# Cross attention: the order of turning probabilities and weighing values on TensorE, and of the matching two copies on ScalarE

**Trace summary.** How to read it: one execution, slowest core, us unless ns; L and a number is a source line. 1 busy time by engine, 2 the same in 40 slices (tenths; PEclk the granted TensorE clock), 3 DMA queues, 4 the chain that set the end, 5 groups by cost and what they waited for, 6 DMA issues and landing times. The chain is left out here.

```text
span 2946.8 us, 61334 instructions
## 1 busy us (share of the span) xinstructions
PE 2793.5 (95%) x23617; PEld 1987.4 (67%) x23617; DVE 2522.0 (86%) x4174; ACT 1558.7 (53%) x3741; POOL 1404.5 (48%) x1537
## 2 busy tenths in 40 slices
PE   7999999999589999999999999998899999999998
PEld 5777777776355555555555555554788888888887
DVE  7888888887599999999999999996887887887886
ACT  6787777777244545454454545454344343443443
POOL 2443444443267777777777777776022221222222
PEclk9999999999799999999999999999999999999999
DMA  3111111110111111111111111115978788887882
GB/s 116 48 36 52 52 36 48 56 32 25 45 44 46 49 48 45 49 48 48 44 46 48 35 48 45 45 36 162 229 184 200 177 198 189 187 199 173 201 201 64
DMA packets 111266, 267.57 MB, mean 91 GB/s; under 512 B 18176, under 2 KB 63872, under 8 KB 94592
## 3 DMA queue, kind: packets, MB, share of 16 engines
q1 hardware_dynamic: 110976, 263.66, 35.3%
HBM read 211.16 MB, written 35.65 MB: 84 GB/s over the span
## 5 line engine op out<-in xcount | busy, mean ns | idle before, releaser
L111 PE MATMUL b_shared<-expert_weights,b_srcT 128*128 128x512 f16 (+1 forms) x3264 | 740.6, 376 | 40.8 <-DVE b_mixed L1104 27.1
L111 PE MATMUL c_acc<-output_weights,c_scaled 128*128 128x256 f16 x4096 | 680.1, 273 | 0.0
L111 PEld LDWEIGHTS b_shared<-expert_weights,b_srcT 128*128 128x128 f16 x3264 | 305.5, 98 | 396.6 <-DVE b_mixed L1104 47.6
L111 PE MATMUL c_acc<-expert_weights,c_scaled 128*128 128x256 f16 x2048 | 560.3, 274 | 4.7 <-DVE c_scaled L1656 4.7
L1768 ACT CAST c_scaled<-c_gated 128x1024 f16<-128x1024 f32 x256 | 259.1, 1012 | 500.3 <-DVE c_gated L1649 287.2
L1261 ACT ACTIVATE b_probs<-b_pair,b_neg_max 128x256 f32<-128x256 f32 x512 | 239.8, 478 | 481.2 <-DVE b_neg_max L1111 481.2
L317 POOL TENSOR_SCALAR a_probs<-a_probs,a_inv_sum 128x256 f32<-128x256 f32 x512 | 256.4, 519 | 438.5 <-DVE a_inv_sum L380 438.5
L937 POOL TENSOR_TENSOR b_partial<-b_mixed 128x512 f32<-128x512 f32 x256 | 351.2, 1372 | 196.3 <-DVE b_mixed L1104 187.5
L111 PEld LDWEIGHTS c_acc<-output_weights,c_scaled 128*128 128x128 f16 x4096 | 402.1, 98 | 49.5 <-issue 0.5
L1656 DVE TENSOR_TENSOR c_scaled<-c_gated,c_scaled 128x1024 f16<-128x1024 f32 x256 | 312.3, 1220 | 99.7 <-ACT c_scaled L1768 95.3
L1104 DVE TENSOR_TENSOR b_mixed<-b_shared,b_gate 128x512 f32<-128x512 f32 x512 | 347.8, 680 | 7.7 <-PE b_shared L111 7.5
(11 more groups left out here) (139 smaller groups left out, 5064.4 us busy)
## 6 DMA issues: line engine op xcount, KB each, us to landing
expert_weights<-gateT_scratch SPq DMA_DIRECT2D x256, 512.0 KB, 11.7
b_crossed<-b_plain SPq DMA_DIRECT2D x512, 32.0 KB, 1.9
headsT_scratch<-b_headsT SPq DMA_DIRECT2D x64, 256.0 KB, 2.7
expert_weights<-headsT_scratch SPq DMA_DIRECT2D x32, 512.0 KB, 11.9
a_raw_next<-in_b_weights SPq DMA_DIRECT2D x16, 656.0 KB, 3.9
b_raw_next<-in_c_wo SPq DMA_DIRECT2D x16, 512.0 KB, 4.5
a_x_in<-in_x SPq DMA_DIRECT2D x16, 256.0 KB, 3.0
a_ctx_raw<-in_ctxT SPq DMA_DIRECT2D x16, 256.0 KB, 4.2
```

The costliest lines, as they stand in the source:

```text
L111: mm = nc.tensor.matmul(out, lhs(a), rhs(b), start=(first and n == 0), stop=(last and n == len(PASSES) - 1))
```

**Starting point.**

| | before |
|---|---|
| median of three runs | 2948.11 us (2943.24 to 2948.66) |
| profiled execution, its own time | 2948.55 us |
| profiled execution, its span | 2946.8 us |
| TensorE matmul busy | 2793.5 us (95%) |
| VectorE busy | 2522.0 us (86%) |
| ScalarE busy | 1558.7 us (53%) |
| GpSimd busy | 1404.5 us (48%) |

**Reference program.**

```python
xn = layernorm(x)
qh, kh, vh = heads(xn @ Wq.T), heads(ctx @ Wk.T), heads(ctx @ Wv.T)
scores = einsum('bhqd,bhkd->bhqk', qh, kh) + attn_mask
probs = softmax(scores, axis=-1)
o = einsum('bhqk,bhkd->bhqd', probs, vh)
x = x + tanh(g_xattn) * (concat_heads(o) @ Wo.T)
# then x = x + tanh(g_ffn) * moe_attention_and_ffn(layernorm(x))
```

**Modification.** Two pairs of calls are exchanged. On ScalarE, in each step the high part of the turned probabilities of pair g - 2 is written ahead of the high part of the heads of pair g - 3. On TensorE, in each step the probabilities of pair g - 1 are turned ahead of the weighing of the values of pair g - 2. No instruction is added or removed, no size changes, and the lists of VectorE and GpSimd stay as they are.

```diff
@@ ScalarE's step @@
             for g in range(STEPS + 3):
                 i, j = g // PAIRS, g % PAIRS
+                if 0 <= g - 2 < STEPS:
+                    turned_high_part(g - 2)
                 if 0 <= g - 3:
                     heads_high_part(g - 3)
-                if 0 <= g - 2 < STEPS:
-                    turned_high_part(g - 2)
                 for m in W_STEP.get(g, ()):
                     weights_high(m)
@@ TensorE's step @@
                             turn_x(i)
                         else:
                             project_v(i, n)
+                if 0 <= g - 1 < STEPS:
+                    turn_probs(g - 1)
                 if 0 <= g - 2 < STEPS:
                     weigh_values(g - 2)
-                if 0 <= g - 1 < STEPS:
-                    turn_probs(g - 1)
```

**Outcome.** The kernel now needs 1.6% more time.

| | before | after |
|---|---|---|
| median | 2947.57 us (4 runs, 2943.24 to 2948.66) | 2995.39 us (4 runs, 2994.22 to 2998.72) |
| span of the profiled execution | 2946.8 us | 2994.8 us |
| VectorE idle until ScalarE's `headsT` copy, whole launch | 30.0 us, 31 times | 86.8 us, 70 times |

The change makes the kernel slower: the ratio is 1.0165, with a 95% interval of 1.0151 to 1.0179, or +47.8 us by the medians. The span grew by 48.0 us. The last residual add of the cross attention started at 743.8 us before and starts at 791.0 us after, 47.2 us later, so the loss lies inside the cross attention and nothing behind it gives it back.

The account below looks back on a forecast made before the run. It took VectorE's in-order loop, with the short ScalarE copies it waits for, as the bound; 3.45 us a sequence over 16 sequences makes 55 us, taken as 53, giving 3001 us, range 2980 to 3016.

Parts of the forecast that it names:

- The cause: Cross attention: VectorE's loop waits for the heads' high part, pushed back behind a ScalarE copy of 1.00 us; slower, chance 0.92.
- Nothing gained by what came earlier: VectorE's low part of the turned probabilities waited only 1.7 us in 117 steps, so bringing its copy forward gains almost nothing.
- Which steps lose: Per sequence, steps without other VectorE work to cover the 1.00 us copy lose: 0.8 + 1.0 + 1.0 + 0.65 us.
- j = 7, 0 and 1: Steps with no VectorE job behind the inverted sums: the whole 1.00 us is added, but 0.8 taken at j = 7.
- j = 4: Step at 411.30 us: the heads' copy would end near 411.92 us, a loss of 0.65 us.
- j = 2, 3, 5 and 6: Steps where VectorE has further work or the heads' copy still ends in time: they lose about nothing.
- The price of the copy: ScalarE's copy of the turned probabilities puts its full 1.00 us ahead of the heads' copy, which takes 0.36 us.
- The last step of a sequence: Step j = 7: a loss of 0.8 us taken, since masks there waited a little for scores anyway.
- sum of 3.45 us a sequence: 0.8 + 1.0 + 1.0 + 0.65 us; 16 sequences make 55 us, taken as 53 for partial first and last steps.
- The other side: TensorE is the true limit, VectorE's stalls cost nothing and earlier turned probabilities smooth its waits: about 2935 us; faster, chance 0.04.

**Why the prediction was right, and which terms were too large.**

**The cause.** The prediction said that the kernel would get slower because ScalarE's copy of the turned probabilities, about 1 us, would stand ahead of its copy of the heads, and that VectorE, whose in-order step begins with the low part of the heads, would stand still for it. That is what was measured. That it stands still there is the main cause: VectorE's wait for the copied heads rose from 30.0 to 86.8 us and the time by 47.8 us (2947.57 to 2995.39 us, ratio 1.0165, interval 1.0151 to 1.0179). With ScalarE's exchange alone the kernel took 3004.57 us, 56.1 us over before; with TensorE's exchange alone it took 2950.06 us, 1.5 us over, with an interval of the ratio from 1.0000 to 1.0018.

That VectorE's list is what makes ScalarE's order matter was shown from its side as well: with both exchanges kept and only VectorE's first mask put ahead of the heads, the kernel took 2962.48 us, 14.0 us over before. With the long copy cut in two, so that 0.47 us and not 0.90 us stood ahead of the heads, it took 2964.84 us, 16.3 us over. ScalarE keeps the order in which its copies are written: in the last step of a sequence TensorE had weighed the values by 451.67 us (450.83 + 0.84), and ScalarE's copy of them started only at 452.31 us, behind the copy that it had begun at 451.41 us. The Trainium skill's "PSUM — Partial Sum Buffer", section "Engine vs sequencer instructions", calls the queues of ScalarE and VectorE "strict FIFO"; this trace agrees.

**Nothing gained by what came earlier: right.** The change lets the turned probabilities come earlier, and the prediction put almost no gain on that. VectorE's low part of them had waited 1.7 us in a stretch of 117 steps, and after the change it waited 0.0 us. VectorE's wait for scores, 4.8 us over the launch, went as well, but the longer wait at the heads took its place.

**Which steps lose: right.** The prediction split a sequence of eight steps, numbered j = 0 to 7, by whether VectorE has other work behind the inverted sums, which it writes near the end of each step. It named j = 7, 0 and 1 with the full price, j = 4 with a part of it, and j = 2, 3, 5 and 6 with about none. From one inverted sum to the next, j = 7, 0, 1 and 4 grew by 0.61, 0.91, 0.91 and 0.58 us, and the other four by 0.00 us (medians of the fourteen inner sequences).

**The price of the copy: too large.** The prediction took the copy's full record, 1.00 us, and set the end of the short copy behind it as start + 1.00 + 0.36 us. In the trace the next instruction of ScalarE starts 0.90 us after the long copy has started (451.41 to 452.31 us). So j = 0 and 1 lost 0.91 us each and not 1.0, and j = 4 lost 0.58 us and not 0.65.

**The last step of a sequence: too large as well.** For j = 7 the prediction took 0.8 us, 1.00 us less a little for masks that waited for scores there before. That wait had held the masks back by 0.29 us, though the profile shows it as 0.20 us idle, and 0.90 less 0.29 us is the 0.61 us that this step lost. With these terms the sum of 3.45 us a sequence was 3.00 us in the trace (47.63 against 44.63 us), and 53 us came out as 47.8 us. The predicted 3001 us was 5.6 us too high.

**The other side: TensorE is not the limit.** The strongest contrary case was that TensorE, 95% busy by the page, sets the pace, so that VectorE's stalls would cost nothing. In the cross attention before it was busier still: 615.5 of the 640 us from 100 to 740 us, or 96%. But TensorE's idle time at VectorE grew by 47.0 us while the time grew by 47.8 us, and a change of VectorE's list alone took 34 of these 47.8 us back: TensorE waited for VectorE's loop. Its earlier turning gave no time either, as TensorE's exchange alone was not faster. A busy share of 96% did not mean that it set the pace. The Trainium skill's "Trainium Kernel Development and Optimization", section "Performance Expectations", calls matmul busy time a bad metric for the distance to the roofline, as matmuls are pipelined. No run here measures that distance; in this trace the busy share misled about the limit, and the waits named it. TensorE's room is small, though: with VectorE's mask ahead of the heads VectorE waited 0.77 us for scores in single steps and 37.9 us in the cross attention, and the time stayed 14.0 us above the kernel before.

**What was not foreseen.** The two halves of the change help each other. ScalarE's exchange alone costs 8 us more than both. One reason is that the turning, when it stands behind the weighing, ends later than the exponents in some steps: at the end of one step j = 7 the long copy started at 455.28 us, where the exponents had ended at 455.04 us. VectorE then waited 1.26 us and not 0.99 us, and 15 such steps account for 4.1 us; the rest lies in the first and the last steps, and its cause stays open.

**What to carry to other kernels.**

When two instructions of an in-order engine are exchanged, price the one that is pushed back, step by step: the start-to-start time of what is put ahead of it, less the time for which its reader has other work in that step. Look at where the reader's own list has it: here the pushed-back copy fed the first instruction of VectorE's step, while the one brought forward fed the fourth and was hardly waited for (1.7 us in 117 steps). Measure the loss from one start to the next of an instruction that comes once in each step; an idle time counts from a recorded end, and here showed 0.48 us where a step grew by 0.58 us. An engine with the highest busy share can still be the one that waits; the chain of waits of the engines that feed it tells.

**What the runs showed of the hardware.**

Consecutive copies of ScalarE overlap in the record. The 128x1024 copy out of PSUM has a duration of 0.99 us and its successor starts 0.90 us after it; the 128x512 copy has 0.57 us and its successor starts 0.47 us after it. VectorE's 128x512 subtraction has 0.69 us and its successor can start 0.61 us after it (410.69 to 411.30 us before the change). In these rows the price of an instruction in a queue is the distance of the starts, not the duration. The Trainium skill's "ScalarE: Activation LUTs", section "What ACT_TABLE_LOAD costs", puts the overlap of back-to-back activations at about 93 ns; the 0.09 and 0.10 us of these copies of ScalarE agree.
